# Six identity transposes ahead of TensorE's first products, behind a wait for the first token chunk

## The chip, the cores and the metric

The kernel runs on one Trainium2 chip, on all 8 of its NeuronCores (cores 0 to 3 are one die, cores 4 to 7 the other). Each core works on its own eighth of the batch, and the cores exchange nothing. The time of a run is the device time of the slowest core in microseconds.

## The reference

64 graphs of 128 nodes go through two attention layers, 384 wide. Each core gets N = 8 graphs. Cut to what matters:

```python
def _L0_gnn_ref(x, encoding_bias, Wq, Wk, Wv, bv, Wo, bo):      # 12 heads of 32
    q = (x @ Wq.T).reshape(B, N, NUM_HEADS, HEAD)
    k = (x @ Wk.T).reshape(B, N, NUM_HEADS, HEAD)
    v = (x @ Wv.T + bv).reshape(B, N, NUM_HEADS, HEAD)
    a = jnp.einsum('bnhd,bmhd->bhnm', q, k) * SCALE + encoding_bias[:, None, :, :]
    ...
    a = jax.nn.softmax(a, axis=-1)
    o = jnp.einsum('bhnm,bmhd->bnhd', a, v).reshape(B, N, HIDDEN)
    return o @ Wo.T + bo

def _L1_gnn_ref(x, attn_bias, wq, ..., alpha2, gamma2):          # 8 heads of 48
    ...
    x = _rmsnorm(x + attn_out, alpha1, gamma1)
    ff = jax.nn.silu(x @ w1 + b1) @ w2 + b2                      # 384 -> 1536 -> 384
    x = _rmsnorm(x + ff, alpha2, gamma2)
    return x

x = _layernorm(x + _L0_gnn_ref(x, adj, ...), axis=-1)
x = _layernorm(x + _L1_gnn_ref(x, adj, ...), axis=-1)
```

## The kernel before

Everything is written out by hand: five instruction streams (TensorE, ScalarE, VectorE, GpSimd, and SyncE, which issues every DMA) with semaphores between them. Nothing is reordered by a scheduler. The order of the code is the order on each engine.

**Tiling.** The 8 graphs of a core form two groups of G = 4 graphs, so 512 tokens (`TOK`). Two layers times two groups are four phases; the program runs through `STEPS` = 16 attention steps, one a graph and layer, and after them the feed-forward part in two halves (`first`, `second`). A product of full precision is made from three products of split operands (`PARTS`: high x high, high x low, low x high). ScalarE makes the high half of an operand by a copy with rounding (`high_w` L686, `high_tokens` L690), VectorE or GpSimd the low half by a subtraction (`low_w` L863, `low_tokens` L868, `low_second_tokens` L1121).

**The start.** SyncE issues, in this order and mostly without a wait: for each of the three chunks c of 128 columns the tokens of the first group, already turned (`tokens[0][:, c]`, which lie in the tile `probs`; semaphore `tokens_loaded[c]`), then a chunk of Wk and one of Wq into `stage`. Then Wv, the bias of V, the first adjacency, all tokens of the second group (`tokens[1]`, which lie in the tile `pT`, one DMA of 768 KB, `tokens_loaded[3]`), the output bias, `x_nat`, and Wo (`load_w("O0")`). The issue of Wo waits on `w_low`, until VectorE has split the last chunk of Wq, since it takes over the staging area. No wait of SyncE in this part is for TensorE.

**TensorE's first work.** The stream starts with `pe.wait_ge(const_made, 2)`: GpSimd has built the identity `ident` (L1097, L1099). Then `first_rows()` (L499) makes the first K and Q rows in one pass, chunk by chunk, as each half arrives: 3 chunks x (K, Q) x 3 parts x 3 output tiles = 54 products of 128x512, each three behind one wait on the high or low half of a weight and one on that of the tokens. The first three need the high half of the first tokens (ScalarE) and the high half of the first Wk chunk, which VectorE makes here (L1018). K goes to banks 4 to 6, Q to banks 0 to 2. After them come `project("V", 0, 0)` (9 products, L469, into bank 7, which is `o_bank`), `score(0)` (24 small products, L518), `project("V", 0, 1)` and `("V", 0, 2)`, and then the steps; step 0 begins with `score(1)` and `project("K", 1, 0)` (L472), which reads the second group's tokens in high and low (`x_T[1]`, the tile `w_o1`, "w_o" in the rows).

**ScalarE and what follows.** After the first splits and the copies of K0 and Q0 out of their banks (L705), ScalarE's stream is strictly this:

```python
            for use in UPFRONT:
                high(*use)
            for c in range(DC):
                high_tokens(1, c)
            for h in range(layer0.heads):
                exp(0, h)
            high_w("O0")
```

So the exponentials of graph 0 (L721, 12 heads) stand behind the split of the second group's tokens, and the split of Wo stands behind them. All later ScalarE work, the exponentials of graph 1 and the copies of the turned probabilities (`copy_pT` L733) among it, stands behind that one. `attend` (L553) waits for `copy_pT`, and `turn_probs` (L539, transposes against the identity) for the normalised probabilities (GpSimd, L1145).

The functions that the change touches are the TensorE stream and `first_rows`.

Of the kernel before, what the change touches and what calls it, by code (L numbers as in the profile page):

```python
# [21 lines left out]
P = 128  # L22
# [91 lines left out]
def build(nc, x, x_turned, adj_in, q0, k0, v0, bv0, o0, bo0, q1, bq1, k1, bk1, v1, bv1, o1, bo1,  # L114
# [13 lines left out]
    with ExitStack() as ctx:  # L128
        def sb(name, shape, dt=F32):
            return ctx.enter_context(nc.sbuf_tensor(name, shape, dt))  # L130

        def sem(name):
            return ctx.enter_context(nc.semaphore(name))


        ident = sb("ident", [P, P])
# [85 lines left out]
        o_bank = bank[:, 7, :]  # L222
# [12 lines left out]
        tokens_loaded = [sem(f"tokens_loaded{i}") for i in range(DC + 1)]  # L235
# [144 lines left out]
        def _(sp):  # L380
            def load_w(name):
                staged, src, _, _ = pieces[name]
                if name in STAGED_BEFORE:

                    before = STAGED_BEFORE[name]
                    if before in W2_LATE:
                        sp.wait_ge(w2_low, W2_LATE.index(before) + 1)
                    else:
                        sp.wait_ge(w_low, W_NO[before])
                sp.dma_start(staged, src).then_inc(w_loaded[name], 16)  # L390
# [62 lines left out]
        def _(pe):  # L453
# [36 lines left out]
            def first_rows():  # L490

                for c in range(DC):
                    for slot, kind in enumerate("KQ"):
                        for k, (a, b) in enumerate(PARTS):

                            pe.wait_ge((w_high, w_low)[a], W_NO[f"{kind}0{c}"])
                            pe.wait_ge((tokens_high, tokens_low)[b], c + 1)
                            for i in range(DC):
                                mm = pe.matmul(bank[:, BANK_OF[kind, 0, i], :], w_slot[:, slot, a, c, i * P:(i + 1) * P], xT[:, b, c, :],  # L499
                                               start=c == 0 and k == 0, stop=c == DC - 1 and k == 2)  # L500
                                if c == DC - 1 and k == 2:
                                    mm.then_inc(j_ready, 1)
# [126 lines left out]


            pe.wait_ge(const_made, 2)
            first_rows()
            for g in range(G - 1):
                project("V", 0, g)
# [44 lines left out]
        def _(act):  # L679
            def high_w(name):  # L680

                staged, _, dst, scale = pieces[name]
                act.wait_ge(w_loaded[name], 16)
                if name in FREED:
                    act.wait_ge(*FREED[name])
                act.activation(dst[:, HIGH], staged, ACT.Copy, scale=scale).then_inc(w_high, 1)  # L686
# [169 lines left out]
        def _(dve):  # L856
            dve.memset(minus_half[:, :], -0.5).then_inc(half_made, 1)

            def low_w(name):

                staged, _, dst, scale = pieces[name]
                dve.wait_ge(w_high, W_NO[name])
                dve.scalar_tensor_tensor(out=dst[:, LOW], in0=staged, scalar=scale, in1=dst[:, HIGH].bitcast(F32),  # L863
                                         op0=ALU.mult, op1=ALU.subtract).then_inc(w_low, 1)
# [408 lines left out]
```

## Time and profile before

| what | value |
|---|---|
| median of 3 runs | 279.93 us (278.36, 279.93, 295.75) |
| the profiled execution | 279.08 us |
| its span, slowest core (core 2) | 277.1 us |
| spans of the 8 cores | 276.1, 275.7, 277.1, 275.6, 275.6, 275.5, 274.3, 275.1 us |
| TensorE busy | 260.1 us (94% of the span), 2080 products |
| VectorE, ScalarE, GpSimd busy | 184.3 (67%), 159.2 (57%), 153.0 us (55%) |

The span runs from the first to the last instruction of a core. The profiled execution's own time is 2.0 us more than the span of its slowest core. Times in the rows are microseconds from the start of that core's span. The median of the runs is 0.9 us above the profiled execution, and the three runs were made apart from it.

### The profile page before, as it was taken

What the parts mean: (1) busy time and instruction counts of PE and PEld (TensorE: products, weight loads), DVE (VectorE), ACT (ScalarE), POOL (GpSimd) and SP (SyncE); (2) the same over time, 40 slices, a digit from 0 to 9 for tenths busy, and PEclk for the clock granted to TensorE, in tenths of its full rate; (3) what the DMA queues carried; (4) which work ended last, traced back from release to release, by engine and by line L of the source; (5) the groups of instructions that cost most, each with busy time, mean ns of one, the idle gap of its engine ahead of it and who ended that gap; (6) DMA issues with size and microseconds to landing.
All of it is one profiled execution on the core that took longest, in us unless ns stands there. A gap on an engine that the chain in (4) does not pass through costs nothing.

```text
span 277.1 us, 6069 instructions; the slowest of 8 cores (274.3 to 277.1 us)
## 1 busy us (share of the span) xinstructions
PE 260.1 (94%) x2080; PEld 228.4 (82%) x2080; DVE 184.3 (67%) x615; ACT 159.2 (57%) x480; POOL 153.0 (55%) x182
## 2 busy tenths in 40 slices
PE   2999999999999899999999899999999999999990
PEld 2888878899788799888798788888999987899980
DVE  2548866999897867737687671469475658325664
ACT  3447977998889668484775876398200267530000
POOL 1005745687847775678779977529922346003331
PEclk9999999999999999999999999999999999999997
DMA  6999572003413320400212202314011011000001
GB/s 162 288 140 269 103 200 87 2 1 118 142 7 112 125 49 28 116 2 1 88 42 61 71 4 85 89 56 149 25 56 60 0 57 56 5 0 2 30 33 52
DMA packets 16958, 20.58 MB, mean 74 GB/s; under 512 B 3360, under 2 KB 16160, under 8 KB 16928
## 3 DMA queue, kind: packets, MB, share of 16 engines
q1 hardware_dynamic: 16928, 20.20, 27.0%
q8 instruction: 17, 0.28, 0.4%
q14 instruction: 13, 0.11, 0.1%
HBM read 17.05 MB, written 3.15 MB: 73 GB/s over the span
## 4 chain that ended last, share of the span: by engine, by line
PE 76%; DMA 9%; DVE 8%; ACT 3%; issue 2%; SPq 1%; POOL 0%; POOLq 0%; ACTq 0%
PE bank L603 18%; PE bank L623 18%; PE bank L472 12%; PE bank L569 9%; DMA stage<-in_L_gnn_Wo_dram 6%; PE bank L469 5%; PE bank L539 4%; PE bank L518 3%; PE bank L553 3%; DMA stage<-in_L_gnn_Wq_dram 3%; DVE w_slot L863 2%; DVE row_abs L927 1%; PE bank L580 1%; PE bank L559 1%; ACT probs L721 1%
## 5 line engine op out<-in xcount | busy, mean ns | idle before, releaser
L721 ACT ACTIVATE probs<-scores,neg_max 128x128 f32<-128x128 f32 x160 | 62.3, 395 | 12.1 <-DVE neg_max L918 10.4
L603 PE MATMUL bank<-xT,w_slot 128*128 128x512 f32 x216 | 51.3, 393 | 0.7 <-DVE xT L966 0.4
L1145 POOL TENSOR_TENSOR probs<-probs,weight 128x512 f32<-128x512 f32 x40 | 40.7, 1042 | 15.7 <-DVE weight L939 13.4
L603 PEld LDWEIGHTS bank<-xT,w_slot 128*128 128x128 f32 x216 | 40.0, 188 | 9.8 <-issue 1.7
L918 DVE CUSTOM_DVE_ANT_0 scores<-bank,adj 128x128 f32<-128x128 f32 x160 | 35.1, 286 | 2.4 <-PE bank L526 2.0
L721 ACT ACTIVATION_READ_ACCUMULATOR probs<-scores,neg_max 128x1 f32 x160 | 30.9, 193 | 0.0
L733 ACT ACTIVATE pT<-bank 128x512 f32<-128x512 f32 x40 | 21.1, 592 | 11.7 <-PE bank L539 11.7
L472 PE MATMUL bank<-xT,w_slot 128*128 128x512 f32 x108 | 27.0, 397 | 0.0
L976 DVE TENSOR_TENSOR gT<-bank,gT 128x512 fp32r<-128x512 f32 x24 | 16.0, 688 | 16.1 <-ACT gT L772 15.9
L1191 POOL TENSOR_TENSOR z_scalars<-z_scalars,minus_half 128x1 f32<-128x1 f32 x8 | 6.4, 794 | 34.6 <-DVE z_scalars L994 34.6
L472 PEld LDWEIGHTS bank<-xT,w_slot 128*128 128x128 f32 x108 | 19.7, 188 | 4.0
L469 PE MATMUL bank<-w_slot,xT 128*128 128x384 f32 x108 | 21.6, 345 | 0.0
L863 DVE SCALAR_TENSOR_TENSOR w_slot<-stage,w_slot 128x1152 fp32r<-128x1152 f32 (+1 forms) x16 | 18.4, 1155 | 3.4 <-ACT w_slot L686 3.4
L539 PE MATMUL bank<-ident,probs 128*128 128x128 f32 x160 | 20.3, 273 | 0.2 <-POOL probs L1145 0.2
L767 ACT ACTIVATE bank<-bank,b_c 128x512 f32<-128x512 f32 x19 | 12.5, 659 | 13.6 <-PE bank L603 13.6
L623 PE MATMUL bank<-w_slot,gT 128*128 128x384 f32 x108 | 20.2, 335 | 0.0
L499 PE MATMUL bank<-xT,w_slot 128*128 128x512 f32 x54 | 15.2, 451 | 5.0 <-DVE w_slot L1018 5.0
L539 PEld LDWEIGHTS bank<-ident,probs 128*128 128x128 f32 x160 | 18.4, 141 | 1.5 <-issue 0.5
L623 PEld LDWEIGHTS bank<-w_slot,gT 128*128 128x128 f32 x108 | 18.9, 188 | 0.2
L469 PEld LDWEIGHTS bank<-w_slot,xT 128*128 128x128 f32 x108 | 18.4, 188 | 0.7
L499 PEld LDWEIGHTS bank<-xT,w_slot 128*128 128x128 f32 x54 | 12.1, 226 | 7.7 <-issue 5.0
L623 PE MATMUL bank<-w_o,gT 128*128 128x384 f32 x96 | 17.9, 334 | 0.0
(129 smaller groups left out, 526.1 us busy)
## 6 DMA issues: line engine op xcount, KB each, us to landing
stage<-in_L_gnn_w_dram SPq DMA_DIRECT2D x8, 576.0 KB, 4.2
x_nat<-in_x_dram SPq DMA_DIRECT2D x2, 768.0 KB, 17.2
x<-x_nat SPq DMA_DIRECT2D x8, 192.0 KB, 3.2
v<-x SPq DMA_DIRECT2D x8, 192.0 KB, 3.4
out_dram<-xb SPq DMA_DIRECT2D x8, 192.0 KB, 1.9
probs<-in_x_turned_dram SPq DMA_DIRECT2D x3, 256.0 KB, 5.3
pT<-in_x_turned_dram SPq DMA_DIRECT2D x1, 768.0 KB, 15.4
stage<-in_L_gnn_Wk_dram SPq DMA_DIRECT2D x3, 192.0 KB, 5.5
```

Of the source, the lines that this page charges most:

```text
L469: mm = pe.matmul(dst[:, 0:D], x_T[ph][:, a, c, i * P:(i + 1) * P], w[:, b, c, :], start=k == 0, stop=k == len(todo) - 1)
L472: mm = pe.matmul(dst, w[:, a, c, i * P:(i + 1) * P], x_T[ph][:, b, c, :], start=k == 0, stop=k == len(todo) - 1)
L499: mm = pe.matmul(bank[:, BANK_OF[kind, 0, i], :], w_slot[:, slot, a, c, i * P:(i + 1) * P], xT[:, b, c, :], start=c == 0 and k == 0, stop= ...
L539: mm = pe.transpose(s_bank[:, q, j * P:(j + 1) * P], probs[:, n % 2, q * HB + j, :], ident[:, :])
L569: mm = pe.matmul(o_bank[:, 0:D], oT[:, a, c, :], w_o[n // N][:, b, c, :], start=k == 0, stop=k == len(todo) - 1)
L603: mm = pe.matmul(f_banks[F_AT[k]], w[:, a, c, (m % PIECE) * P:(m % PIECE + 1) * P], xT[:, b, c, :], start=i == 0, stop=i == len(todo) - 1)
L623: mm = pe.matmul(s_bank[:, n % 3, 0:D], gT[:, m, a, g * P:(g + 1) * P], place[:, b, at, :], start=m == order[0] and i == 0, stop=m == orde ...
L721: op = act.activation(probs[:, n % 2, h, :], scores[:, h, :], ACT.Exp, scale=-1.0, bias=neg_max[:, n % 2, h:h + 1], accum_out=row_sum[:, n ...
L733: act.activation(pT[:, q * HB:(q + 1) * HB, :].rearrange("p h k -> p (h k)"), s_bank[:, q, :], ACT.Copy).then_inc(pT_ready, 1)
L863: dve.scalar_tensor_tensor(out=dst[:, LOW], in0=staged, scalar=scale, in1=dst[:, HIGH].bitcast(F32), op0=ALU.mult, op1=ALU.subtract).then_ ...
L918: op = dve.tensor_tensor_reduce(out=scores[:, h, :], in0=s_bank[:, j, c * P:(c + 1) * P], in1=adj[:, n % N, :], scale=-1.0, scalar=HIGHEST ...
L1145: pool.tensor_tensor(probs[:, n % 2, hs, :], probs[:, n % 2, hs, :], weight[:, n % 2, hs].unsqueeze(2).to_broadcast([P, HB, P]), ALU.mult) ...
```

## The change

One wait and six transposes are put between the wait for the identity and `first_rows()`. The transposes read the identity as both operands and write the first 128 columns of bank 7. Nothing reads what they write: the first later writer of the bank is `project("V", 0, 0)`, which starts a new sum there. No other stream is changed.

```diff
             pe.wait_ge(const_made, 2)
+            pe.wait_ge(tokens_loaded[0], 16)
+            for _ in range(6):
+                pe.transpose(o_bank[:, 0:P], ident[:, :], ident[:, :])
             first_rows()
             for g in range(G - 1):
                 project("V", 0, g)
```

TensorE's instructions at the very start of its stream, of the two kernels against each other (L499 are the products of `first_rows`, L469 the first V projection):

```order
 L452 UNCONDITIONAL_BRANCH
+L634 MATMUL bank<-ident 128x128 x6
 L499 MATMUL bank<-xT,w_slot 128x512 x54
 L469 MATMUL bank<-w_slot,xT 128x384 x9
```

Six instructions are new and none has moved against another. The streams of the four other engines hold the same instructions in the same order.

## Rows read from the trace of the kernel before

**Rows 1.** Spans and mean granted clock of three of the eight cores

```profile
core 0: 276.1 us, clock 0.994
...
core 2: 277.1 us, clock 0.994
...
core 6: 274.3 us, clock 0.993
```

**Rows 2.** Chain that ended last, core 2, to 45 us: start, us, what

```profile
4.47 7.55 DMA stage<-in_L_gnn_Wq_dram
...
13.19 16.30 DMA stage<-in_L_gnn_Wo_dram
...
29.52 1.17 ACT w_slot L686
...
34.73 1.45 ACT pT L733 x3
...
36.23 0.43 PE bank L553 x8
```

**Rows 3.** Timeline of TensorE, core 2: start, us, instruction, count [idle before]

```profile
5.01 15.22 PE L499 MATMUL bank<-xT,w_slot 128*128 128x512 f32 x54 [5.01 <-DVE w_slot L1018]
20.07 1.75 PE L469 MATMUL bank<-w_slot,xT 128*128 128x384 f32 x9
```

**Rows 4.** Timeline of ScalarE and VectorE, core 2

```profile
4.06 0.63 ACT L690 ACTIVATE xT<-probs 128x512 fp32r<-128x512 f32 x1 [2.05 <-DMA probs<-in_x_turned_dram]
4.55 0.36 DVE L1018 CAST w_slot<-stage 128x384 fp32r<-128x384 f32 x1 [3.70 <-DMA stage<-in_L_gnn_Wk_dram]
```

**Rows 5.** Transposes against the identity, core 2: durations ns min/median/max, and twelve in the chain

```profile
L539 PE MATMUL bank<-ident,probs x160: 270/272/299, 31.6 to 173.8; 128*128 128x128 f32 x160
...
41.40 1.31 PE bank L539 x12
```

**Rows 6.** TensorE's timeline in four narrow windows, core 2: pace of the 54 products

```profile
6.43 1.06 PE L499 MATMUL bank<-xT,w_slot 128*128 128x512 f32 x2
...
8.56 1.06 PE L499 MATMUL bank<-xT,w_slot 128*128 128x512 f32 x2
...
15.77 0.61 PE L499 MATMUL bank<-xT,w_slot 128*128 128x512 f32 x2
...
17.81 0.39 PE L499 MATMUL bank<-xT,w_slot 128*128 128x512 f32 x1
```

**Rows 7.** Windows by engine, core 2: us, busy (x) of five engines, PEclk, DMA share, GB/s

```profile
5.00:6.00 1.00, 0.98 (x2) 0.82 (x3) 0.98 (x2) 0.00 (x0) 0.00 (x0) 1.00 0.84 153
...
274.00:277.00 3.00, 0.00 (x0) 0.00 (x0) 0.48 (x1) 0.00 (x0) 0.22 (x1) 0.50 0.18 66
```

**Rows 8.** The same instructions on core 6

```profile
3.52 0.63 ACT L690 ACTIVATE xT<-probs 128x512 fp32r<-128x512 f32 x1 [1.51 <-DMA probs<-in_x_turned_dram]
...
4.42 14.12 PE L499 MATMUL bank<-xT,w_slot 128*128 128x512 f32 x54 [4.42 <-DVE w_slot L1018]
18.37 1.75 PE L469 MATMUL bank<-w_slot,xT 128*128 128x384 f32 x9
...
18.84 1.66 ACT L690 ACTIVATE w_o<-pT 128x512 fp32r<-128x512 f32 x3
...
26.54 1.15 ACT L686 ACTIVATE w_slot<-stage 128x1152 fp32r<-128x1152 f32 x1
```

**Rows 9.** The same instructions on core 0

```profile
5.87 14.39 PE L499 MATMUL bank<-xT,w_slot 128*128 128x512 f32 x54 [5.87 <-DVE w_slot L1018]
20.10 1.75 PE L469 MATMUL bank<-w_slot,xT 128*128 128x384 f32 x9
...
22.41 1.68 ACT L690 ACTIVATE w_o<-pT 128x512 fp32r<-128x512 f32 x3 [1.74 <-DMA pT<-in_x_turned_dram]
...
28.62 1.15 ACT L686 ACTIVATE w_slot<-stage 128x1152 fp32r<-128x1152 f32 x1
```

**Rows 10.** ScalarE and TensorE behind the second tokens and Wo, core 2

```profile
22.71 1.68 ACT L690 ACTIVATE w_o<-pT 128x512 fp32r<-128x512 f32 x3 [2.06 <-DMA pT<-in_x_turned_dram]
...
27.34 4.39 PE L472 MATMUL bank<-w_o,w_slot 128*128 128x512 f32 x18 [0.42 <-POOL w_o L1121]
...
29.52 1.17 ACT L686 ACTIVATE w_slot<-stage 128x1152 fp32r<-128x1152 f32 x1 [0.51 <-DMA stage<-in_L_gnn_Wo_dram]
```

## The prediction

> **What bounds the kernel now.** I looked first at the cores: their spans differ by up to 2.8 us although they run one program, core 2 is the slowest with 277.1 and core 6 the fastest with 274.3 [rows 1]. The granted clock is 0.99 on all, so the difference is not one of a throttled core. The change acts in the first 6 us, so I then read the chain that ended last up to 45 us. On the slowest core it does not pass through the first products at all. It goes over the DMA of the last Wq chunk, the DMA of Wo (13.19 to 29.49), ScalarE's split of Wo at 29.52 and ScalarE's later work, and comes back to TensorE only at 36.23 [rows 2]. From there on the steps follow one another, TensorE is busy for 94% of the span, and what is late at 36 us is late at the end.
>
> TensorE sits idle for its first 5.01 us and then has 54 products [rows 3]. Their pace changes. At 6.43 and at 8.56 us two products take 1.06 us together, and the 2.13 us between these starts are five steps of 0.427 us: 512 columns at 1.2 GHz. At 15.77 us two take 0.61 us, one takes 0.39 us, so they start 0.22 us apart, and the 2.04 us to 17.81 are nine steps of 0.227 us, near the 0.213 that 512 columns take at 2.4 GHz [rows 6]. The PEclk column shows 1.00 for 5 to 6 us already, and 0.50 only at the end [rows 7]; in the first microseconds it has nothing to show the low level by, and I go by the pace. How long the low level lasts follows from the count. Core 2 needs 20.07 - 5.01 = 15.06 us to the next group [rows 3]; 54 products at 0.227 would be 12.26, and each at the low level costs 0.20 more, so 14 of them were slow: 6.0 us. Core 0 by the same sum (20.10 - 5.87 = 14.23) had 10 slow ones, 4.2 us [rows 9], and core 6 (18.37 - 4.42 = 13.95) 8.5, 3.6 us [rows 8]. So from the first product to the rise of the clock there passed 3.6, 4.2 and 6.0 us on three cores with the same work: the moment is partly drawn.
>
> **The wait.** It asks for the first token chunk. ScalarE waits for the same DMA and starts on it at 4.06 us on core 2 and 3.52 on core 6 [rows 4, 8]. The first product needs that chunk's high half anyway, and a weight that VectorE finishes at 4.91 (4.55 + 0.36) [rows 4], so the wait alone delays nothing. Behind it on TensorE stand only the transposes and the products. I cost it at nothing; its cover is the 0.95 us between 4.06 and 5.01.
>
> **The six transposes.** Twelve transposes against the identity take 1.31 us at the high level, 0.109 each, and one by itself lasts 0.272 [rows 5]. At the low level none is in the trace. Bounds: 6 x 0.109 = 0.65 us if the level does not matter to them, 6 x 0.272 = 1.63 us if they do not overlap. I take twice the spaced value, as the products' pace also halves: 6 x 0.218 = 1.31 us. From 4.06 that ends at 5.37, so the first product comes at 5.37 and not 5.01, 0.36 us late (bounds 0 and 0.7). On core 6: 3.52 + 1.31 = 4.83 against 4.42, 0.41 late [rows 8].
>
> **What they may give.** TensorE becomes active 0.95 us sooner (4.06 against 5.01). If the clock's rise follows activity and the transposes are activity, it comes 0.95 us sooner on the mean, in single executions by nothing or by up to the 2.4 us that lie between the slowest and the fastest rise (6.0 - 3.6). Each microsecond taken from the low level saves 1 - 0.227/0.427 = 0.47 us. Net on core 2: 0.95 x 0.47 = 0.45 us gained; the later start costs 0.36 x 0.53 = 0.19 (the rest of it comes out of slow time). The 54 products would end about 0.25 us sooner; by the extremes 0.9 us sooner (2.4 x 0.47 - 0.19) to 0.4 us later (all of the later start and nothing back). No row of the kernel before has a transpose in the slow stretch, so this term stays a draw.
>
> **What it meets downstream.** This decides my forecast. ScalarE's exponentials of graph 0 stand behind its split of the second group's tokens, and that waited 2.06 us for a DMA, to 22.71, on core 2; on the same core ScalarE then waited another 0.51 us for Wo's DMA, to 29.52, and TensorE's next K projection waited 0.42 us for the low half of those tokens [rows 10]. SyncE issues both DMAs without a wait for TensorE (the issue of Wo waits for VectorE's split of Wq), so neither lands sooner when TensorE does. How much slack is there? On core 6 no such waits are shown, and Wo's split starts 26.54 - 18.37 = 8.17 us behind the first V projection [rows 8]: TensorE's own rate. On core 2, 20.07 + 8.17 would be 28.24, and it was 29.52: 1.28 us of slack. On core 0, 20.10 + 8.17 = 28.27 against 28.62, from the second tokens alone: 0.35 us of slack [rows 9]. So on the slowest core every gain of the start ends in a longer wait for the two DMAs, and a start later by up to 1.28 us is hidden as well. On core 0, 1.0 us faster, a gain is lost too. On cores like core 6 a gain passes, but they don't set the time. What is late next, once the first products end sooner, is thus the second group's tokens and then Wo.
>
> **The sum.** 279.08 (profiled execution: span 277.1 + 2.0 around it) + 0 (the wait) + 0.19 (later start) - 0.45 (sooner rise) + 0.26 (given back at the two landings) = 279.1. The median of the runs is 279.93, of which 0.85 lies within what the runs differ by; I stay with the profiled execution's figure.
>
> **Rivals.**
> 1. *The gain passes through.* If the DMAs of the second tokens and of Wo land early enough on every core, as they do on core 6 [rows 8], TensorE sets the time again. For it speaks that the landings differ by over 1 us between cores; against it that two of the three cores here are held by them [rows 9, 10]. By the row's terms 0.25 to 0.9 us, and about 0.3 more if the slowest rises are cut most: 279.08 - 0.8 = 278.3.
> 2. *The transposes do not count, and the clock's rise comes later.* The first products start 0.36 to 0.41 us late, TensorE is not seen as active any sooner, and on a core where the later start lets a moment pass at which the clock could have risen, the rise is late by up to the 2.4 us between the rises here. That is 2.4 x 0.47 + 0.19 = 1.3 us. It decides beyond the slack: on core 2 at 1.28, so nearly nothing there; on core 0, 1.3 - 0.35 = 0.95 us takes 276.1 to 277.05; with both on core 2 (1.3 and a start later by the upper bound of 0.7 x 0.53) 0.3 us over it. Where the landings are also early on that core, the part beyond the slack grows to at most the whole. I price the case at 279.08 + 0.5 = 279.6. For it speaks that nothing in the trace shows that transposes raise the clock, against it that they are as dense as the products.
> 3. *The change does nothing to the clock, and the start is hidden.* The transposes fit into the 0.95 us (if they take 0.65), the clock rises at the same moment: 279.1 as well, by another way.
>
> The Trainium skill has a rule on rival 2 ("TensorE: Matmul & The Clock Gate", Part 4 on the PE-mode transpose): a transpose in transpose mode does not count as busy for the clock gate in the same way as a matmul. By it the term of 0.45 us would be zero and the products of core 2 would end 0.19 to 0.36 us later, which the landings there hide. No row of the kernel before can confirm it, since its transposes all run amid products at the high level.
>
> **How the numbers follow.** I give 0.63 to the forecast with rival 3 in it (a change of the start that the landings absorb, within 0.3 us), 0.17 to rival 1, 0.16 to rival 2, and 0.04 to something that I do not see. The time is that of the likeliest, 279.1. The range: 278.3 of rival 1 lowered, and 279.6 of rival 2 raised, by what landings and rises draw anew in each execution; core 2 lay 1.0 us above the next core, and that can go either way. This gives 277.6 to 280.6, which also holds the two lower of the three runs shown. A measurement of this kernel can tell about 2% from no change, 5.6 us; the largest term here is 1.3 us. So faster 0.02, same 0.96, slower 0.02, and these small chances are for the unseen case alone.
>
> **What would show each step.** In the changed kernel's TensorE timeline six L634 rows should start near the moment at which ScalarE starts on the first chunk (3.5 to 4.5 us) and take about 1.3 us together; 0.7 or 1.6 would be my bounds. The first product should start 0.2 to 0.4 us behind what its weight allows on cores like 2 and 6, and unchanged on core 0. The stretch from TensorE's first instruction to the rise should be of 3.6 to 6 us if transposes count; if that holds only from the first product on, rival 2's premise is right. ScalarE's waits for `pT` and Wo should be longer where the first products end sooner. The forecast is wrong if the spans of the slowest cores fall by about as much as their first V projection comes sooner, and wrong altogether if anything moves by more than 2 us behind 36 us.

## The result, and the profile after

The changed kernel takes 295.19 us (median of 6 runs, 294.57 to 297.06) against 279.75 us for the kernel before (median of 6, 277.93 to 295.75, five of them at 281.3 or less). The ratio is 1.057, 95% interval 1.048 to 1.066: slower by 5.7%. In the profiled execution of the changed kernel only two of the eight cores are slower, and they show a lower granted clock. Below, a "slow pair" is cores 0-1, 2-3, 4-5 or 6-7 with a span over 286 us. Each of the six runs of the changed kernel had one or more, 11 of 24 pairs together; of the six runs of the kernel before, one was at 295.75 us.

Spans and mean granted clock, changed kernel:

```profile
core 2: 275.3 us, clock 0.994
core 3: 276.1 us, clock 0.995
...
core 6: 292.7 us, clock 0.890
core 7: 292.5 us, clock 0.889
```

Six cores ran as before, at 275.1 to 276.1 us [rows 1]; the pair 6-7 took 17 us more. Windows of TensorE on core 6, then on core 2 of the same execution (us, PE busy and count, PEclk, DMA share, GB/s):

```profile
10.00:13.00 3.00, 3.00 (x15) 1.00 0.99 307
14.00:20.00 6.00, 6.00 (x24) 0.81 0.98 252
20.00:100.00 80.00, 80.00 (x663) 0.81 0.29 83
100.00:170.00 70.00, 68.77 (x669) 0.81 0.21 57
176.00:286.00 110.00, 109.24 (x644) 1.00 0.17 45
```

```profile
14.00:20.00 6.00, 6.00 (x30) 1.00 0.98 267
20.00:100.00 80.00, 77.89 (x746) 1.00 0.35 93
```

From 10 to 13 us core 6 runs at full clock, from 14 to 170 at 0.81, and from 176 us on at 1.00 again. The 0.81 is neither of TensorE's two levels (1.2 and 2.4 GHz; rows 7 show the lower as 0.50) but lies between them, at 0.81 x 2.4 = 1.94 GHz. In the same windows core 2 issues 746 products and core 6 only 663. Products of the attention part (mean ns of one after the busy time) and of the feed-forward part (ns min/median/max, first and last start), core 6 first, then core 2:

```profile
L472 PE MATMUL bank<-xT,w_slot 128*128 128x512 f32 x108 | 30.7, 439 | 0.0
L603 PE MATMUL bank<-xT,w_slot x216: 387/389/499, 174.0 to 259.9; 128*128 128x512 f32 x108
```

```profile
L472 PE MATMUL bank<-xT,w_slot 128*128 128x512 f32 x108 | 27.0, 397 | 0.0
L603 PE MATMUL bank<-xT,w_slot x216: 387/389/499, 156.6 to 242.5; 128*128 128x512 f32 x108
```

Shares of the chain that ended last, by engine, on core 6, and then on core 2 of the kernel before:

```profile
PE 95%; issue 1%; DMA 1%; DVE 1%; POOL 0%; ACT 0%; POOLq 0%
...
PE 76%; DMA 9%; DVE 8%; ACT 3%; issue 2%; SPq 1%; POOL 0%; POOLq 0%; ACTq 0%
```

The transfers that took 9% of the chain of core 2 before, Wo's among them [rows 2], are down to 1%: at this clock TensorE itself is what the rest waits for. The attention products (L472) are 11% longer on core 6, 439 against 397; those of the feed-forward part (L603) last the same on both cores. The first of them starts at 174.0 us on core 6 and at 156.6 on core 2. That difference, 17.4 us, is the whole difference of the two spans, so all of it is lost before the feed-forward part begins. The reduced stretch ends there too: by the trace's clock record at 174.2 us on core 6, and on all 18 slow cores of the profiles with slow pairs between 1.0 us ahead of the first L603 and 1.9 us behind it.

The start itself went nearly as forecast. TensorE's timeline on core 2 and then on core 3 (start, us), and ScalarE's on core 3:

```profile
3.63 1.51 PE L634 MATMUL bank<-ident 128*128 128x128 f32 x6 [3.63 <-DMA probs<-in_x_turned_dram]
4.79 14.44 PE L499 MATMUL bank<-xT,w_slot 128*128 128x512 f32 x54
19.07 1.75 PE L469 MATMUL bank<-w_slot,xT 128*128 128x384 f32 x9
```

```profile
4.79 13.51 PE L499 MATMUL bank<-xT,w_slot 128*128 128x512 f32 x54
18.14 1.75 PE L469 MATMUL bank<-w_slot,xT 128*128 128x384 f32 x9
```

```profile
21.96 1.68 ACT L693 ACTIVATE w_o<-pT 128x512 fp32r<-128x512 f32 x3 [3.25 <-DMA pT<-in_x_turned_dram]
28.75 1.17 ACT L689 ACTIVATE w_slot<-stage 128x1152 fp32r<-128x1152 f32 x1 [0.49 <-DMA stage<-in_L_gnn_Wo_dram]
```

The six transposes hold TensorE from 3.63 to 4.79, when the first product starts: 1.16 us. Core 3 has its first V projection at 18.14, sooner than any core shown of before [rows 3, 8, 9], and then ScalarE waits 3.25 us for the second tokens and 0.49 for Wo. Its span, 276.1, is all the same the longest of the six untouched cores. The gain at the start went into waits for the two DMAs, the waits that core 2 had before [rows 10].

### The profile page after: what moved, and what is told of

The parts are those of the page before. It is cut to its first block, busy times and chain, and to the rows that moved or that the text cites. A ratio compares the mean times of both kernels' runs of the same rounds, so it can differ in the third digit from the quotient of the medians.

```text
span 292.7 us, 6082 instructions; the slowest of 8 cores (275.1 to 292.7 us)
## 1 busy us (share of the span) xinstructions
PE 279.6 (96%) x2086; PEld 247.8 (85%) x2086; DVE 185.1 (63%) x615; ACT 160.4 (55%) x480; POOL 152.3 (52%) x182
## 4 chain that ended last, share of the span: by engine, by line
PE 95%; issue 1%; DMA 1%; DVE 1%; POOL 0%; ACT 0%; POOLq 0%
PE bank L603 17%; PE bank L623 17%; PE bank L472 15%; PE bank L469 10%; PE bank L569 10%; PE bank L539 7%; PE bank L499 5%; PE bank L518 5%; PE bank L553 4%; PE bank L559 1%; PE bank L485 1%; PE bank L526 1%; DMA probs<-in_x_turned_dram 1%; PE bank L580 1%; PE bank L634 1%
## 5 line engine op out<-in xcount | busy, mean ns | idle before, releaser
L603 PE MATMUL bank<-xT,w_slot 128*128 128x512 f32 x216 | 51.3, 393 | 0.4 <-DVE xT L969 0.3
L603 PEld LDWEIGHTS bank<-xT,w_slot 128*128 128x128 f32 x216 | 40.1, 188 | 9.5 <-issue 1.5
L736 ACT ACTIVATE pT<-bank 128x512 f32<-128x512 f32 x40 | 21.7, 594 | 19.2 <-PE bank L539 19.2
L472 PE MATMUL bank<-xT,w_slot 128*128 128x512 f32 x108 | 30.7, 439 | 0.0
L724 ACT ACTIVATION_READ_ACCUMULATOR probs<-scores,neg_max 128x1 f32 x160 | 30.3, 189 | 0.0
L472 PEld LDWEIGHTS bank<-xT,w_slot 128*128 128x128 f32 x108 | 23.0, 219 | 4.2
L1194 POOL TENSOR_TENSOR z_scalars<-z_scalars,minus_half 128x1 f32<-128x1 f32 x8 | 6.4, 794 | 34.5 <-DVE z_scalars L997 34.5
L469 PE MATMUL bank<-w_slot,xT 128*128 128x384 f32 x108 | 24.2, 378 | 0.0
L539 PE MATMUL bank<-ident,probs 128*128 128x128 f32 x160 | 23.4, 302 | 0.0
L539 PEld LDWEIGHTS bank<-ident,probs 128*128 128x128 f32 x160 | 21.4, 155 | 1.3
L469 PEld LDWEIGHTS bank<-w_slot,xT 128*128 128x128 f32 x108 | 20.9, 219 | 0.8
L955 DVE TENSOR_TENSOR y<-bank,xb 128x384 f32<-128x384 f32 x16 | 8.9, 556 | 18.4 <-PE bank L569 18.4
L770 ACT ACTIVATE bank<-bank,b_c 128x512 f32<-128x512 f32 x19 | 12.5, 659 | 13.5 <-PE bank L603 13.5
L689 ACT ACTIVATE w_slot<-stage 128x1152 fp32r<-128x1152 f32 (+1 forms) x16 | 15.4, 960 | 3.7 <-DMA stage<-in_L_gnn_Wq_dram 2.3
```

Source lines behind the costliest of these rows:

```text
L469: mm = pe.matmul(dst[:, 0:D], x_T[ph][:, a, c, i * P:(i + 1) * P], w[:, b, c, :], start=k == 0, stop=k == len(todo) - 1)
L472: mm = pe.matmul(dst, w[:, a, c, i * P:(i + 1) * P], x_T[ph][:, b, c, :], start=k == 0, stop=k == len(todo) - 1)
L539: mm = pe.transpose(s_bank[:, q, j * P:(j + 1) * P], probs[:, n % 2, q * HB + j, :], ident[:, :])
L603: mm = pe.matmul(f_banks[F_AT[k]], w[:, a, c, (m % PIECE) * P:(m % PIECE + 1) * P], xT[:, b, c, :], start=i == 0, stop=i == len(todo) - 1)
L724: op = act.activation(probs[:, n % 2, h, :], scores[:, h, :], ACT.Exp, scale=-1.0, bias=neg_max[:, n % 2, h:h + 1], accum_out=row_sum[:, n ...
L736: act.activation(pT[:, q * HB:(q + 1) * HB, :].rearrange("p h k -> p (h k)"), s_bank[:, q, :], ACT.Copy).then_inc(pT_ready, 1)
```

## The experiments

Each was run some 6 to 14 times beside the kernel before, in five batches; a batch had a chip of its own. I call them chips P, Q, R, S and T. The table counts slow pairs over all executions, and the median of those executions that had none.

| chip | kernel | slow pairs | executions with one | median without one |
|---|---|---|---|---|
| P | before | 20 of 140 | 14 of 35 | 278.7 |
| P | e1, wait only | 7 of 48 | 6 of 12 | 278.7 |
| P | e2, transposes, no wait | 7 of 52 | 5 of 13 | 278.6 |
| P | e3, products behind low tokens | 1 of 48 | 1 of 12 | 279.0 |
| P | e4, wait, two transposes | 5 of 48 | 5 of 12 | 278.8 |
| R | before | 35 of 68 | 17 of 17 | none |
| R | e9, the change | 24 of 32 | 8 of 8 | none |
| R | e10, as e3 | 4 of 24 | 3 of 6 | 279.3 |
| R | e11, wait, three products | 43 of 56 | 14 of 14 | none |
| S | before | 7 of 92 | 4 of 23 | 278.7 |
| S | e12, the change | 13 of 32 | 8 of 8 | none |
| S | e13, the change, zero tokens | 0 of 48 | 0 of 12 | 278.5 |
| S | e14, products behind low Wk | 4 of 48 | 3 of 12 | 279.4 |
| S | e15, wait, twelve transposes | 21 of 28 | 7 of 7 | none |
| T | before | 4 of 116 | 3 of 29 | 279.7 |
| T | e16, the change | 3 of 48 | 3 of 12 | 279.5 |
| T | e17, as e2 | 2 of 52 | 2 of 13 | 279.7 |
| T | e18, as e1 | 0 of 48 | 0 of 12 | 279.5 |

**Chip P.** All edits stand in the same place, between the wait for the identity and `first_rows()`.

```diff
+            pe.wait_ge(tokens_loaded[0], 16)          # e1; e4 too
+            for _ in range(6):                         # e2; range(2) in e4
+                pe.transpose(o_bank[:, 0:P], ident[:, :], ident[:, :])
+            pe.wait_ge(tokens_low, 1)                  # e3, alone
```

> The wait for the first token chunk alone, no transposes. Theory A (the transposes are early TensorE activity, and that is what brings the stretch at a granted clock of 0.81): as before, 278 to 280 us, all cores near 0.99. Theory B (it is the wait, which lines up the start of the products): 295 us with at least one pair of cores at 0.89. Theory C (the clock stretch is the chip's lottery and no matter of the kernel): some executions of this kernel and of the kernel before alike near 295.

> The six transposes without the wait, so right behind the identity at about 1.6 us, and then a pause of about 2 us before the first product. Theory A, if it is activity adjoining the products: as before, 279 us, since the pause takes the transposes out of the activity that leads to the rise. If it is the transposes as such: 295. Theory B: 279, there is no wait.

> No transposes; the first product waits for the low half of the first tokens, so it starts 0.4 to 0.5 us later than before. Rival D (the later start of the products lets more of their operands be ready, so that they run denser when the clock rises, and this brings the 0.81): near 295 us. Theory A: 279 us plus at most 0.3, and TensorE's first products at 5.5 instead of 5.0.

> The wait and two transposes instead of six: 0.5 us of activity from about 3.6 us. Theory A as a dose: between the kernel before and the change, some executions at 279 and some at 295. If any early activity will do: all near 295. If the six must bridge to the first product: 279.

Between executions without a slow pair, the wait alone gives 0.998 (0.995 to 1.001) of the kernel before, e2 1.000 (0.997 to 1.002), e3 1.001 (0.999 to 1.003), e4 1.001 (0.999 to 1.003). The wait alone did not raise the share of slow pairs (7 of 48 against 20 of 140), which speaks against theory B, though nothing shows what the change itself would have done on this chip. But the main finding was on the other side: the kernel before itself had a slow pair in 14 of 35 executions, so the lower clock is not the change's own. Theory C could no longer be left out.

**Chip Q.** The change (e5), twelve transposes (e6), the first product behind the second low chunk of tokens (e7), and three plain products for the transposes (e8):

```diff
+            pe.wait_ge(tokens_low, 2)                  # e7, alone
+            pe.wait_ge(tokens_loaded[0], 16)           # e8
+            for _ in range(3):
+                pe.matmul(o_bank[:, 0:P], ident[:, :], ident[:, :], start=True, stop=True)
```

> The change itself once more, beside other kernels on one chip. In the first four experiments the kernel before had a pair of cores at a clock of 0.89 in 14 of 35 executions (20 of 140 pairs, 0.14), so the slow pair is not the change's alone. Theory C (nothing but chance and the chip): 4 or 5 of 12 executions near 295, the rest near 279. Theory E (the change makes the slow pair likelier): 9 to 12 of 12 near 295 or above, 0.4 to 0.5 of the pairs.

> Twelve transposes instead of six: TensorE is active from 3.6 us without a gap, and the products start near 6.6 us. Theory E with the clock's rise as the lever (early activity raises the clock early, and the products then run at full pace sooner): at least as many slow pairs as the change, 0.4 or more. If the lever is how early the products start, fewer than before: 0.1 or less. Where no pair is slow: about 279.5.

> No transposes; the first product waits for the second low chunk of tokens, so it starts near 9 us. Only 1 of 48 pairs was slow where it started 0.3 us later (before: 0.14). Theory E by the rise: none or almost none is slow, and the median is 280 to 282, since the start is 4 us later and part of it is hidden. Theory C: 4 or 5 of 12 near 297.

> The wait and three plain products of the identity with itself in place of the six transposes, about the same 1.3 to 1.5 us of TensorE. If early activity of any kind is the lever: as e5_change. If it is the transposes as such: as the kernel before (0.14 of the pairs).

This chip told nothing of the theories. All its executions, those of before too, had mean clocks of 0.93 to 0.98 on all eight cores; in the profiles the 0.81 comes there in several short stretches. Medians: before 287.65, e5 286.67, e6 287.28, e8 286.96, e7 290.77. The change cost nothing here, where no core is spared anyway. The first product 4 us later cost 3.1 us.

**Chip R.** The change (e9), e3 (e10) and e8 (e11) again, the same edits.

> The change a third time, in the hope of a chip like that of the first four experiments. On the chip of e5 to e8 every kernel ran at 0.94 to 0.97 in all executions, and the change was no slower than the kernel before (286.67 against 287.65). Theory C (the reduced clock comes from the chip and by chance, not from the change): here again the change's executions fall near 279 and near 295 in the same shares as those of the kernel before. Theory E (on a chip that reduces the clock only now and then, the change makes it likelier): a share near 1 for the change, and 0.2 to 0.5 for the kernel before.

> The first product behind the first low tokens, once more (e3: 1 slow pair of 48, the kernel before 20 of 140). If the later start truly avoids the reduced clock: at most 2 of 48 pairs where the kernel before has 0.14. If that was luck: the share of the kernel before.

> The wait and three plain products of the identity in place of the six transposes. Theory E with early activity as the lever: the same share of slow pairs as the change in e9. With the transposes as such: the share of the kernel before. Theory C: the share of the kernel before in both.

Here every execution of the kernel before had a slow pair: its median is 295.40, that of the change 295.49, that of e11 295.44. By the time alone theory C would hold. The pairs speak otherwise: 0.51 before, 0.75 with the change, 0.77 with three plain products. One slow pair of four is enough for the slowest core's time, so the time can't get worse while the share does. And e10, whose products start behind the first low tokens, had a share of 0.17 and three untouched executions of six where before had none of 17; its median is 287.53. (The ratio on record, 0.945, sets those three against executions that all had a slow pair, so it prices a slow pair and not the edit.)

**Chip S.** e12 is the change. e13 is the change with these two lines edited; e14 waits with `pe.wait_ge(w_low, 1)` alone; e15 is the change with `range(12)`.

```diff
-                act.activation(x_T[t][:, HIGH, c, :], tokens[t][:, c, :], ACT.Copy).then_inc(tokens_high, 1)
+                act.activation(x_T[t][:, HIGH, c, :], tokens[t][:, c, :], ACT.Copy, scale=0.0).then_inc(tokens_high, 1)
...
-                dve.tensor_tensor(x_T[0][:, LOW, c, :], tokens[0][:, c, :], x_T[0][:, HIGH, c, :].bitcast(F32),
+                dve.tensor_tensor(x_T[0][:, LOW, c, :], x_T[0][:, HIGH, c, :].bitcast(F32), x_T[0][:, HIGH, c, :].bitcast(F32),
```

> The change as yardstick. Theory E (the earlier TensorE's clock rises, the likelier a pair falls to 0.81 a few us later): a larger share of slow pairs than the kernel before on this chip, as 0.75 against 0.51 in e9. Theory C (chance and the chip): the same share.

> The change, but with zeros for the first group's tokens and for the high halves of the second's (the K, Q and V of layer 0 are then partly or wholly zero). Every instruction, wait and transfer stays. Theory L (the 0.81 is set off by the electrical load of the first products at full clock): no or far fewer slow pairs than in e12, median near 279. Theory T (it is set off by timing or activity alone, whatever the data): the share of e12.

> No transposes; the first product waits for the first low half of Wk and starts about 1 us later than before. Theory E: a smaller share of slow pairs than the kernel before, at most the 0.17 against 0.51 of e10, and untouched executions at 279 to 280. Theory C: the share of the kernel before.

> Twelve transposes: TensorE active from 3.6 us as in e12, products from about 6.6 us, 1.5 us later than in e12. If the lever is the early rise of the clock: the share of e12. If it is the early start of the products: below the kernel before, as e14.

This chip brought the clearest result. The change: 295.03 against 279.09, ratio 1.058 (1.054 to 1.062), as in the first measurement. Spans and clock of e12:

```profile
core 0: 292.4 us, clock 0.886
core 1: 292.5 us, clock 0.887
core 2: 275.6 us, clock 0.993
```

e13 computes something else than the kernel does, but with the same instructions, waits and transfers; only the data differ, and not one of 48 pairs was slow: 278.53, ratio 0.999 (0.996 to 1.002). TensorE's windows on core 0, e12 and then e13:

```profile
12.00:20.00 8.00, 8.00 (x33) 0.81 0.97 227
20.00:170.00 150.00, 148.77 (x1331) 0.81 0.26 73
```

```profile
12.00:20.00 8.00, 8.00 (x38) 1.00 0.94 267
20.00:170.00 150.00, 145.61 (x1482) 1.00 0.26 74
```

Theory T fell and theory L held: the data of the products take part. The fall of e12's core 0 comes at 11.6 us, amid the 54 first products, whose token operand is zero in e13; the zeros reach into later products of layer 0 as well, so e13 alone does not tell which products count. Twelve transposes, with which the products start 1.2 us later than with six (6.2 against 5.1 us, means over the cores), had the largest share on this chip, 0.75, at 296.40 us. So it is not the early start of the products but TensorE's early activity. e14 had the share of the kernel before (0.08 both) and, untouched, 0.6 us more: the expectation "a smaller share" was not met, and on this chip there was little to avoid.

**Chip T.** The change (e16) beside its two parts (e17 as e2, e18 as e1).

> The change as yardstick for e17 and e18 on one chip. Theory E: all or nearly all executions at 295 or above, a share of slow pairs well over that of the kernel before (0.41 against 0.08 on the chip of e12).

> Six transposes at 1.5 us, and then no work of TensorE until the first product near 5 us. Theory E (what counts is activity that runs into the products and so raises the clock early): the share of the kernel before. If the transposes act by themselves, wherever they stand: the share of e16.

> The wait alone. Theory E: the share of the kernel before and no change of the time. Theory B (the wait lines the cores up): the share of e16.

On this chip a slow pair is rare in all four: 3 of 48 with the change, 4 of 116 before. The expectation for e16, all or nearly all at 295 us, was missed: 3 of 12 were. Ratios of the executions without a slow pair: 1.001 (0.998 to 1.004), 1.000 (0.997 to 1.003), 1.001 (0.998 to 1.004). The change itself did not clearly move the share, so the batch can't tell its parts apart. What it shows is the change where no pair falls: 279.45 against 279.72 in the untouched executions.

**The rise.** The clock record of a trace begins at the rise: on core 2 of the profile before its first entry stands at 10.81 us, and between 10.70 and 10.99 us the starts of the products go from 0.427 to 0.225 us apart. Means of this moment over the eight cores, one profile each:

| kernel | mean rise, us |
|---|---|
| before | 9.5 |
| wait only (e1, e18) | 9.7, 10.3 |
| transposes without the wait (e2, e17) | 10.1, 9.4 |
| wait and two transposes (e4) | 9.4 |
| the change (first profile, e9, e12, e16) | 8.7, 8.4, 8.7, 8.4 |
| wait and three products (e11) | 8.3 |
| wait and twelve transposes (e15) | 8.3 |
| the change with zeros (e13) | 8.1 |
| products behind low tokens (e3, e10), low Wk (e14) | 10.5, 11.0, 10.6 |

So six transposes that run into the products bring the rise some 1 us forward, and the same six at 1.5 us, with a pause behind them (e2, e17), do not.

The same records say something of theory E. Five of the profiles hold slow pairs (the first of the change, e9, e11, e12, e15): nine slow pairs and eleven untouched ones. In every slow pair the core that rose first did so at 6.6 to 7.9 us. In the untouched pairs it was at 6.9 to 9.4 us, and later than 7.9 in eight of the eleven. The two cores of a slow pair fell to 0.81 within 0.3 us of each other, 1.7 to 5.8 us behind their rises, also where those rises lay 2.4 us apart (cores 6 and 7 of e11, 4 and 5 of e15). On chip Q, where e7 rose at 13.5 us on the mean and e5 at 8.5, all cores of both fell 4.0 to 7.1 us behind their rise: the fall follows the rise and not the time on the clock. But an early rise is not enough: three pairs of e16 (chip T) and two of e13 (zeros) had a core that rose by 7.5 us, and none of them fell.

## Why the prediction was wrong

**The step that failed** is the price of a sooner rise of the clock. The sum counted it as a gain only, 0.45 us by 0.95 x 0.47, and had no term for the clock behind the rise, which it took to be full: "the granted clock is 0.99 on all, so the difference is not one of a throttled core". That holds for the one execution profiled. Behind the rise there is a second draw, whether a pair of cores falls to 0.81 some microseconds later and stays there through the attention steps, and the change raises its odds: 13 of 32 pairs against 7 of 92 (chip S), 24 of 32 against 35 of 68 (chip R), and in the first measurement six of six executions (11 of 24 pairs) against one of six. One such pair costs 292.7 - 275.3 = 17 us, some 65 times the 0.26 us that the prediction's terms leave, and with four pairs a share of 0.4 leaves 0.6^4 = 0.13 of the executions untouched if pairs are drawn apart. The chance of slower by over 2% was put at 0.02. Which chip the measurement meets is part of the outcome: on chip T the change did not clearly raise the share (3 of 48 against 4 of 116), and its median there, 280.2 us, lies inside the range forecast, while on chip R the kernel before is at 295.40 itself.

**What hinted at it** stood in the table: one of three runs of the kernel before took 295.75 us, and none of the terms could make 17 us. The prediction passed over it and called 0.85 us the difference between runs. It should have asked what makes a run 17 us longer, and whether the change touches that.

**The wait costs nothing**: right (e1 0.998, e18 1.001).

**The transposes**, 1.31 us forecast with bounds 0.65 and 1.63, took 1.16 us from the first to the first product behind them, 0.19 each, a little under twice the 0.109 of rows 5. The later start was sized too large: 0.36 and 0.41 us were forecast for cores 2 and 6. Their first product came 0.19 us behind its weight (on core 2 at 4.79, the weight at 4.60) against 0.10 and 0.11 in the profile before, so 0.1 us late.

**They count for the clock**: the rise came about 1 us sooner (9.5 us before, 8.4 to 8.7 with the change), the forecast 0.95. The prediction's way to the moment of the rise was sound: it put 6.0, 4.2 and 3.6 us between first product and rise on cores 2, 0 and 6, and the clock record has 5.8, 4.0 and 3.4. The Trainium skill's rule that a transpose does not count as busy in the same way ("TensorE: Matmul & The Clock Gate", Part 4) is not borne out here: with transposes the rise came at 8.4 us (e9) and with plain products at 8.3 (e11), and the shares of slow pairs were 0.75 and 0.77.

**The landings absorb the gain**: right where it could be seen. Core 3 above waited 3.25 us for the second tokens; on chip T the first V projection starts at 18.95 us with the change (mean of the cores, e16) and at 20.00 with the wait alone (e18), and the executions without a slow pair took 279.45 and 279.50 us, with 279.72 before.

**Rival 2** had the sign and the wrong mechanism: it put the clock's rise later and priced 0.5 us. Rival 1 gave no time on the slowest core. The true case was in the 0.04 for something unseen.

The Trainium skill ("TensorE: Matmul & The Clock Gate", Part 1) tells of a limiter of peak current that takes a die to 13/16 of the clock when dense products run on three of its cores, and that all-zero operands don't trip. The 0.81 of the windows and e13's zeros agree. That it takes the whole die does not: here it fell on pairs, one of the die's two (cores 6 and 7 at 0.89, cores 4 and 5 at 0.995). And all cores run the same dense products in every execution, yet with the kernel before most were spared on chips P, S and T.

**Open.** That the change raises the odds is shown on chip S and, less clearly, on chip R. That it does so by the sooner rise rests on e15 and on the clock records read afterwards, and why a sooner rise makes the fall likelier was not shown. In the first 16 us TensorE's products run beside ScalarE's and VectorE's splits and transfers of some 250 GB/s, and a sooner rise puts more of them into full clock; that is an argument, not a measurement. The wait and the transposes were never told apart on a chip where the change raised the share. Why chips differ from 4 of 116 to 35 of 68 with one and the same kernel is not known. Whether a later start is a better kernel isn't settled: e3 (1 of 48 against 20 of 140) and e10 (4 of 24 against 35 of 68) say that it avoids slow pairs for 0.3 us, e14 does not.

## What to carry to other kernels

Work that only warms TensorE may cost far more than it can give, on some chips: half a microsecond was to be had, and the clock's fall took 17. When one run among a few is several per cent off, find the clock of its cores before pricing anything, and count how often it happens, per pair of cores and beside the kernel before on the same chip; a median over few runs turns a shift of odds into a step of 5%. And where a start is gated by transfers, as here, making its engine faster gives nothing to the end.

## What the hardware showed that I had not expected

A reduced clock of 0.81 sets in at 10.8 to 13.7 us in the profiles with slow pairs, lasts until 174 to 175.5 us, and ends although TensorE is as busy in the feed-forward part behind it (109.24 of 110 us at 1.00, against 80.00 of 80 at 0.81). Whether it comes depends on the operands' data (0 of 48 pairs with zeros, 13 of 32 without) and on what TensorE did ahead of its first products (7 of 92 with nothing, 13 of 32 with six transposes, 21 of 28 with twelve). The same program is at 279 us on one chip, at 287 on a second and at 295 on a third in nearly all executions. On core 1 of e11 the clock even fell back to 0.50 in mid-kernel, between two windows at 1.00. It fell at 34.5 us, near the end of an idle time of TensorE of 2.34 us (32.55 to 34.89). Core 5 of e16 shows the same: idle from 24.96 to 27.36 us, and the clock at 0.50 from 27.3 to 30.7. The windows of e11:

```profile
30.00:34.00 4.00, 2.50 (x16) 1.97 (x14) 3.74 (x2) 4.00 (x19) 1.18 (x2) 1.00 0.36 54
35.00:37.00 2.00, 2.00 (x36) 1.18 (x39) 0.00 (x0) 2.00 (x9) 0.00 (x0) 0.50 0.99 60
40.00:44.00 4.00, 4.00 (x28) 3.75 (x27) 3.19 (x16) 3.10 (x11) 2.35 (x4) 1.00 0.73 208
```
